# The experts' second product as three fp32r products of high and low parts

### What is the reference?

```python
def _L1_ffn_ref(x, router_w, w1, w2, w3):      # x 4 x 1024 x 128, 8 experts, hidden 341
    flat = x.reshape(-1, C)
    probs = jax.nn.softmax(flat @ router_w.T, axis=-1)
    topk_probs, topk_idx = jax.lax.top_k(probs, 2)
    topk_probs = topk_probs / (jnp.sum(topk_probs, axis=-1, keepdims=True) + 1e-09)
    gates = jnp.einsum('nk,nke->ne', topk_probs, jax.nn.one_hot(topk_idx, 8))
    h1 = jnp.einsum('nc,ehc->neh', flat, w1)
    h3 = jnp.einsum('nc,ehc->neh', flat, w3)
    h = jax.nn.silu(h1) * h3
    y = jnp.einsum('neh,ech->nec', h, w2)      # the product that is changed
    return jnp.einsum('ne,nec->nc', gates, y)
```

### What does the change do?

w2 is split once into a high part (fp32r, by ScalarE, beside the last three head projections) and a low part (the rest, by GpSimd, in place); each chunk has its own load semaphore. In each tile the turned hidden rows are copied as a high part by ScalarE, and VectorE subtracts to make the low part, where VectorE had made one copy. The second product is then high*high + high*low + low*high for each of the three chunks: nine fp32r matmuls instead of three fp32 ones. The two parts lie in the unused columns of lnT_hi and lnT_lo.

```diff
@@ -192,6 +192,8 @@
         x_hi, x_lo = ([part[:, b * P:(b + 1) * P] for b in range(2)] for part in (lnT_hi, lnT_lo))
 
         w2_s = [wq_s[0:CHUNK, :].rearrange("p (e c) -> p e c", c=C), wvD_s[0:CHUNK], xc[0:CHUNK, :].rearrange("p (e c) -> p e c", c=C)]
+        w2_hi = [wv_hi[0:CHUNK, :].rearrange("p (e c) -> p e c", c=C), ln1[0:CHUNK].bitcast(F32R), xt[0:CHUNK].bitcast(F32R)]
+        w2_lo = [raw.bitcast(F32R) for raw in w2_s]
 
         spare, used = probs[:].rearrange("p m n -> p (m n)"), [0]
 
@@ -206,7 +208,8 @@
         spent = v_ext[:].rearrange("p n c -> p (n c)")
         silu1 = [place(HID), spent[:, 0:HID]]
         hidden = [qk_sum[:, k * 3 * CHUNK:(k + 1) * 3 * CHUNK] for k in range(2)]
-        hiddenT = [qk_hi[:].bitcast(F32)[:, k * 3 * P:(k + 1) * 3 * P].rearrange("p (k n) -> p k n", n=P) for k in range(2)]
+        hiddenT_hi, hiddenT_lo = ([part[:, (2 + 3 * b) * P:(5 + 3 * b) * P].rearrange("p (k n) -> p k n", n=P) for b in range(2)]
+                                  for part in (lnT_hi, lnT_lo))
 
         y_in = probs[:].rearrange("p m n -> p (m n)").rearrange("p (h k n c) -> p h k n c", k=2, n=4, c=C)
         y_out = [place_of[:, 4 * h:4 * h + 4, :].rearrange("p n c -> p (n c)") for place_of in (t1[:], ln1[:], spent[:, 0:TILES * C].rearrange("p (n c) -> p n c", c=C), xt[:]) for h in range(2)]
@@ -216,7 +219,7 @@
         bank_c = [psum(f"bank_c{h}", [P, 512]) for h in range(2)]
 
 
-        loaded = {n: sem(f"{n}_loaded") for n in ("cst", "wqk", "wv", "attn", "router", "w2", "tok")}
+        loaded = {n: sem(f"{n}_loaded") for n in ("cst", "wqk", "wv", "attn", "router", "tok")}
         x_loaded, w13_loaded, w13_parts = sem("x_loaded"), sem("w13_loaded"), sem("w13_parts")
         consts_made, pool_made = sem("consts_made"), sem("pool_made")
 
@@ -281,7 +284,9 @@
         scattered = [sem(f"scattered{k}") for k in range(SLOTS8)]
         x_turned, x_hi_ready, x_lo_ready = sem("x_turned"), sem("x_hi_ready"), sem("x_lo_ready")
         h13_ready, silu_ready, hidden_ready = sem("h13_ready"), sem("silu_ready"), sem("hidden_ready")
-        hidden_turned, hiddenT_ready = sem("hidden_turned"), sem("hiddenT_ready")
+        hidden_turned, hiddenT_high, hiddenT_ready = sem("hidden_turned"), sem("hiddenT_high"), sem("hiddenT_ready")
+        w2_high, w2_low = sem("w2_high"), sem("w2_low")
+        w2_loaded = [sem(f"w2_loaded{c}") for c in range(3)]
         y_ready, y_kept = sem("y_ready"), sem("y_kept")
         y_loaded = [sem(f"y_loaded{h}") for h in range(HALVES)]
         y_added, y_scaled, y_turned = sem("y_added"), sem("y_scaled"), sem("y_turned")
@@ -327,12 +332,12 @@
                 load_x(i)
             last = IMAGES - 1
             sp.wait_ge(A[1].filled, A[1].full(last, "v"))
-            sp.dma_start(w2_s[2], w2T[:, 2]).then_inc(loaded["w2"], 16)
+            sp.dma_start(w2_s[2], w2T[:, 2]).then_inc(w2_loaded[2], 16)
             sp.wait_ge(wv_high, 3)
             sp.wait_ge(heads_made, 7)
-            sp.dma_start(w2_s[1], w2T[:, 1]).then_inc(loaded["w2"], 16)
+            sp.dma_start(w2_s[1], w2T[:, 1]).then_inc(w2_loaded[1], 16)
             sp.wait_ge(Cb[0].filled, Cb[0].full(last, "qsum"))
-            sp.dma_start(w2_s[0], w2T[:, 0]).then_inc(loaded["w2"], 16)
+            sp.dma_start(w2_s[0], w2T[:, 0]).then_inc(w2_loaded[0], 16)
 
             def load_rows(t, row):
                 k = t % SLOTS8
@@ -654,8 +659,10 @@
                 at_least(pe, y_kept, t)
                 for c in range(3):
                     rows = min(CHUNK, HID - c * CHUNK)
-                    last = mm(bank_c[1][:, 0:C], hiddenT[k % 2][0:rows, c, :],
-                              w2_s[c][0:rows, bass.ds(e, 1), :].rearrange("p a c -> p (a c)"), start=(c == 0), stop=(c == 2))
+                    hi, lo = hiddenT_hi[k % 2], hiddenT_lo[k % 2]
+                    for n, (h_part, w_part) in enumerate(((hi, w2_hi), (hi, w2_lo), (lo, w2_hi))):
+                        last = mm(bank_c[1][:, 0:C], h_part[0:rows, c, :], w_part[c][0:rows, bass.ds(e, 1), :].rearrange("p a c -> p (a c)"),
+                                  start=(c == 0 and n == 0), stop=(c == 2 and n == 2))
                 last.then_inc(y_ready, 1)
 
             experts = {}
@@ -687,7 +694,7 @@
             turn_x(1, 1)
             pe.wait_ge(w13_low, 2)
             pe.wait_ge(hidden_cleared, 1)
-            pe.wait_ge(loaded["w2"], 48)
+            pe.wait_ge(w2_low, 3)
             for t in range(FFN_TILES):
                 tile(t)
                 if t == 0:
@@ -754,6 +761,10 @@
                     act.wait_ge(c.filled, c.full(IMAGES - 1, "pv", K - 1))
                 nc.scalar.copy(w13_hi[:, part], w13_raw[:, part]).then_inc(w13_parts, 1)
 
+            def split_w2(c):
+                act.wait_ge(w2_loaded[c], 16)
+                nc.scalar.copy(w2_hi[c], w2_s[c]).then_inc(w2_high, 1)
+
             def keep_wv():
                 for h in range(2):
                     act.wait_ge(wv_turned, h + 1)
@@ -778,6 +789,8 @@
                     nc.scalar.activation(vh_hi[:, hd % RING, :], bank_s[hd % 2][:, :], ACT.Copy, scale=g_head[:, hd:hd + 1]).then_inc(vh_high, 1)
                     if i == IMAGES - 1 and hd in (1, 4):
                         split_w13(slice(4 * (hd // 4) * HID2, 4 * (hd // 4 + 1) * HID2))
+                    if i == IMAGES - 1 and hd >= 5:
+                        split_w2((2, 1, 0)[hd - 5])
 
             def keep_ln2T(i, h):
                 uses, bank = routing(i, h)
@@ -832,6 +845,11 @@
                 at_least(act, h13_ready, t - 1)
                 nc.scalar.copy(x_hi[k % 2], bank_a[1][:, 0:P]).then_inc(x_hi_ready, 1)
 
+            def high_hiddenT(t, k):
+                act.wait_ge(hidden_turned, t + 1)
+                at_least(act, y_ready, t - 1)
+                nc.scalar.copy(hiddenT_hi[k % 2][0:CHUNK], bank_c[0][0:CHUNK, 0:3 * P].rearrange("p (k n) -> p k n", n=P)).then_inc(hiddenT_high, 1)
+
             def keep_y(t, k):
                 act.wait_ge(y_ready, t + 1)
                 if not isinstance(t, int) or t >= SLOTS8:
@@ -844,6 +862,8 @@
                 silu(t, t % SLOTS8)
                 if t + 2 < FFN_TILES:
                     high_part(t + 2, (t + 2) % SLOTS8)
+                if t >= 1:
+                    high_hiddenT(t - 1, (t - 1) % SLOTS8)
                 if t >= 2:
                     keep_y(t - 2, (t - 2) % SLOTS8)
 
@@ -859,6 +879,7 @@
                     copy_ln2(last, 1)
                 if t == 8:
                     gate_exps(last)
+            high_hiddenT(FFN_TILES - 1, (FFN_TILES - 1) % SLOTS8)
             for t in (FFN_TILES - 2, FFN_TILES - 1):
                 keep_y(t, t % SLOTS8)
 
@@ -1254,17 +1275,17 @@
                 at_least(dve, hidden_turned, t - 1)
                 V.tensor_tensor(hidden[k % 2][:, 0:HID], silu1[k % 2], bank_s[k % 2][:, H13 + HID:H13 + HID2], ALU.mult).then_inc(hidden_ready, 1)
 
-            def keep_hiddenT(t, k):
-                dve.wait_ge(hidden_turned, t + 1)
-                at_least(dve, y_ready, t - 1)
-                V.tensor_copy(hiddenT[k % 2][0:CHUNK], bank_c[0][0:CHUNK, 0:3 * P].rearrange("p (k n) -> p k n", n=P)).then_inc(hiddenT_ready, 1)
+            def low_hiddenT(t, k):
+                dve.wait_ge(hiddenT_high, t + 1)
+                V.tensor_tensor(hiddenT_lo[k % 2][0:CHUNK], bank_c[0][0:CHUNK, 0:3 * P].rearrange("p (k n) -> p k n", n=P),
+                                hiddenT_hi[k % 2][0:CHUNK].bitcast(F32), ALU.subtract).then_inc(hiddenT_ready, 1)
 
             def tile(t):
                 multiply(t, t % SLOTS8)
                 if t + 2 < FFN_TILES:
                     low_part(t + 2, (t + 2) % SLOTS8)
                 if t >= 1:
-                    keep_hiddenT(t - 1, (t - 1) % SLOTS8)
+                    low_hiddenT(t - 1, (t - 1) % SLOTS8)
 
             low_part(0, 0)
             low_part(1, 1)
@@ -1293,7 +1314,7 @@
                     late_table()
                 if t == 18:
                     set_gates(last)
-            keep_hiddenT(FFN_TILES - 1, (FFN_TILES - 1) % SLOTS8)
+            low_hiddenT(FFN_TILES - 1, (FFN_TILES - 1) % SLOTS8)
 
 
             def add_first(h):
@@ -1337,6 +1358,10 @@
 
             def place_pad(e):
                 G.indirect_dma_start(xs_dram, bass.IndirectOffsetOnAxis(ap=pad_slots[:, e:e + 1], axis=0), pads[:, e, :], None).then_inc(pads_stored, 16)
+
+            def low_w2(n, c):
+                pool.wait_ge(w2_high, n + 1)
+                G.tensor_tensor(w2_lo[c], w2_s[c], w2_hi[c].bitcast(F32), ALU.subtract).then_inc(w2_low, 1)
 
             def image(i):
                 for n, which in ((1, None), (3, 0), (6, 1), (7, None)):
@@ -1352,7 +1377,12 @@
                         scatter_rows(i - 1, range(2 * hd, 2 * hd + 2))
                     elif i >= 1:
                         scatter_rows(i - 1, range(hd, hd + 1))
+                if i == IMAGES - 1:
+                    low_w2(0, 2)
+                    low_w2(1, 1)
                 rstds(i, 2)
```

(2 more changed lines are left out.)

### Where does the old version spend its time?

The page is one execution under the profiler, slowest core; times in us unless marked ns, Lnnn a source line. Parts: engine busy times, 40 slices in busy tenths (PEclk is TensorE's granted clock), DMA queues, the critical chain, the costliest instruction groups (busy, mean ns, idle before and its releaser), DMA issues.

```text
span 510.5 us, 9308 instructions
## 1 busy us (share of the span) xinstructions
PE 440.2 (86%) x2929; PEld 382.0 (75%) x2929; DVE 318.8 (62%) x871; ACT 193.5 (38%) x398; POOL 161.6 (32%) x168
## 2 busy tenths in 40 slices
PE   5888999998999998899964967989989889999657
PEld 2358867786767896568953857988978889999656
DVE  3981597556787656965576575758654545555346
ACT  3061342632434515337124413443333334444243
POOL 1000100001032431324323570337777744444400
PEclk9666999999899998999989888989999999999969
DMA  6900010000100000100001011112332222222197
GB/s 210 301 2 1 1 41 2 0 2 1 41 27 17 23 13 30 76 16 23 17 11 59 27 39 43 49 48 70 80 82 81 81 63 65 60 65 69 38 264 230
DMA packets 28869, 30.21 MB, mean 59 GB/s; under 512 B 5074, under 2 KB 24146, under 8 KB 28696
## 3 DMA queue, kind: packets, MB, share of 16 engines
q1 hardware_dynamic: 24248, 20.09, 13.9%
q0 software_dynamic: 4576, 9.53, 5.5%
HBM read 17.44 MB, written 12.16 MB: 58 GB/s over the span
## 4 chain that ended last, share of the span: by engine, by line
PE 65%; DVE 16%; issue 6%; DMA 5%; ACT 4%; POOL 3%; SPq 1%; POOLq 0%; DVEq 0%; ACTq 0%
PE bank_c L376 26%; PE bank_s L376 20%; PE bank_a L376 10%; PE bank_c L647 3%; DVE row_max_sb L903 2%; DVE values_sb L964 2%; DMA y_dram<-probs_sb 2%; POOL y_dram L1378 1%; DMA probs_sb<-xs_dram 1%; PE bank_a L626 1%; DVE v_ext_sb L896 1%; PE bank_a L418 1%; PE bank_c L447 1%; DVE ln_sb L936 1%; ACT qk_sum_sb L728 1%
## 5 line engine op out<-in xcount | busy, mean ns | idle before, releaser
L1335 POOL DMA_INDIRECT xs_dram<-ln_rows_sb,slots_sb x64 | 67.5, 1054 | 96.4 <-DVE slots_sb L1068 31.3
L1378 POOL DMA_INDIRECT y_dram<-probs_sb x71 | 68.0, 957 | 67.8 <-ACT probs_sb L839 61.1
L376 PE MATMUL bank_c<-v_ext_sb,probs_sb 128*128 128x129 f32 x512 | 62.7, 283 | 4.8 <-issue 3.5
L376 PEld LDWEIGHTS bank_c<-v_ext_sb,probs_sb 128*128 128x128 f32 x512 | 61.0, 199 | 6.7 <-issue 6.7
L778 ACT ACTIVATE values_sb<-bank_s,g_head_sb 128x1024 fp32r<-128x1024 f32 x32 | 35.3, 1115 | 75.2 <-PE bank_s L376 61.6
L1327 POOL TENSOR_TENSOR rstd_sb<-var_eps_sb,minus_half_sb 128x4 f32<-128x4 f32 x16 | 16.5, 1029 | 135.9 <-DVE var_eps_sb L930 135.9
L376 PE MATMUL bank_c<-values_sb,wp_hi_sb 128*128 128x256 f32 x256 | 55.4, 294 | 0.0
L376 PE MATMUL bank_s<-probs_sb,lnT_hi_sb 128*128 x142 | 52.2, 367 | 2.7 <-DVE lnT_lo_sb L1250 1.4
L903 DVE TENSOR_REDUCE row_max_sb<-bank_a 128x1 f32<-128x512 f32 x64 | 41.7, 684 | 13.4 <-PE bank_a L376 13.4
L376 PEld LDWEIGHTS bank_c<-values_sb,wp_hi_sb 128*128 128x128 f32 x256 | 43.7, 197 | 5.3 <-issue 4.4
L376 PE MATMUL bank_s<-probs_sb,lnT_lo_sb 128*128 x142 | 46.1, 324 | 0.0
(11 more groups left out here) (189 smaller groups left out, 899.1 us busy)
## 6 DMA issues: line engine op xcount, KB each, us to landing
probs_sb<-xs_dram SPq DMA_DIRECT2D x71, 66.0 KB, 2.0
probs_sb<-y_dram SPq DMA_DIRECT2D x16, 256.0 KB, 5.0
w_rest_sb<-in_w_dram SPq DMA_DIRECT2D x1, 2728.0 KB, 13.0
xc_sb<-in_x_dram SPq DMA_DIRECT2D x4, 512.0 KB, 3.3
y_dram<-probs_sb POOLq DMA_INDIRECT x71, 2.3
xs_dram<-ln_rows_sb,slots_sb POOLq DMA_INDIRECT x64, 2.3
xs_dram<-pads_sb SPq DMA_DIRECT2D x1, 528.0 KB, 7.6
wq_s_sb<-in_wq_dram SPq DMA_DIRECT2D x1, 512.0 KB, 3.8
```

The source lines that it names most:

```text
L376: return nc.tensor.matmul(bank, lhsT, rhs, start=start, stop=stop)
L1335: G.indirect_dma_start(xs_dram, bass.IndirectOffsetOnAxis(ap=slots[:, i, k:k + 1], axis=0), ln2x(i)[:, k // TILES, k % TILES, :], None).th ...
L1378: G.indirect_dma_start(y_dram, bass.IndirectOffsetOnAxis(ap=x_rows[k][:, C:C + 1].bitcast(I32), axis=0), y_rows[k], None).then_inc(scatter ...
```

### How fast was the old version?

| what | before |
|---|---|
| median of 3 runs | 515.69 us |
| profiled execution | 512.28 us, span 510.5 us |
| TensorE busy | 440.2 us, 86% of the span |
| VectorE busy | 318.8 us, 62% |
| ScalarE busy | 193.5 us, 38% |
| GpSimd busy | 161.6 us, 32% |
| granted TensorE clock, mean | 0.936 |
| TensorE on the chain that ended last | 65% |
| VectorE copy of the turned hidden rows, 114x384 | 71 times, 0.548 us each |
| VectorE product of the halves, 128x341 | 71 times, 0.51 us each |
| ScalarE copy of the result, 128x128 | 71 times, 0.267 us each |

### Did it help?

New time over old: 1.0311, so slower.

The changed kernel takes 531.58 us (median of 9 runs, 529.29 to 533.47) against 515.69 us: ratio 1.0311, 95% interval [1.0287, 1.0336], slower by 3.1% or 15.9 us. The forecast was 536 us.

What follows compares the result with a forecast made beforehand. TensorE was taken to bound the expert tiles and set the end: 515.7 + 23.4 (added matmul time) - 5 (idle time behind GpSimd's scatters) + 2 (split of w2) = 536 us, range 516 to 549.

Steps and rivals of the forecast that it cites:

- the time that comes back: In some 24 expert tiles GpSimd's scatters need 2.52 us against 2.04; longer tiles remove most of TensorE's idle time: -5 us.
- this floor: Second product on TensorE: a pass or matmul with 4-byte weights takes 0.11 us, which fewer columns don't lower.
- +0.33 us a tile: Second product on TensorE: nine matmuls at 0.11 us replace 0.66 us; times 71 tiles, +23.4 us.
- The start cost: Just before the first tile: the split of w2 ends on GpSimd after a normalisation, estimated at +2 us.
- The longer chain between the engines: Hidden rows' high part (ScalarE) and low part (VectorE): fits a 2.37 us tile; with faster matmuls holds it near 2.1 or above.
- only the moving columns count: Second product: fp32r weights load faster, product 0.54 us, kernel 509 us; chance 0.17, shared with no change.
- a narrow fp32r matmul costs 0.22 us: Second product: as dear as fp32 matmuls, 1.98 us a product, +94 us, kernel about 605 us; chance 0.15.

### Why was the prediction right in direction and size, and where a step missed?

The change replaces the three fp32 matmuls of each tile's second product, recorded as six passes, by nine fp32r matmuls, which carry high and low parts. The kernel went from 515.69 to 531.58 us; 536 us was forecast, range 516 to 549. The step that missed is the time that comes back where GpSimd holds the tiles.

**The main cause is the three additional matmuls per tile on TensorE, each at the price of its 128 columns of 4-byte weights, 0.11 us.** The prediction read this floor from the router's fp32 product, whose passes of 8 columns came every 0.106 us. It holds for fp32r: with half the moving columns (64 of w2's 128) the nine still came every 0.11 us and a tile still took 2.39 us; with half the weight columns (64 of the 128 hidden rows) they came every 0.06 us. The Trainium skill, page "TensorE: Matmul & The Clock Gate", section "LDWEIGHTS (loading the stationary operand)", states a load time of columns / 1.2 ns, regardless of rows. By it an estimate for 128 columns is 107 ns, and the trace agrees with its 0.11 us. The predicted +0.33 us a tile measured +0.34 us (2.39 against 2.05 us). That TensorE's load alone suffices was shown in the old kernel: with three more transposes per tile and nothing else it took 529.65 us, ratio 1.0289 [1.0244, 1.0334], against the change's 1.0311 [1.0287, 1.0336].

**The mis-sized term is what comes back: -5 was predicted, about -10 us measured.** The mechanism was named rightly: in tiles 10 to 33 GpSimd makes two indirect stores a tile at 1.26 us each, 2.52 us, more than TensorE needed. But its size was read from one window of 40 us, in which TensorE idled for 6.4 us. The whole of tiles 10 to 41 took 79.55 us, where 31 tiles of 2.05 us are 63.6: 16 us more than plain tiles need, 10.2 us of them idle on TensorE, the rest other work of its own and a short time of low clock. After the change they took 80.37 us, 0.8 more instead of 31 x 0.34 = 10.5, so 9.7 us came back. That GpSimd holds this stretch was shown by giving it eight more stores in the old kernel: it grew from 79.55 to 89.49 us, and the kernel by 9.6 us.

**The start cost was forecast at +2 us and measured +3.1 us, by another mechanism.** The prediction had the first tile wait for GpSimd's split of w2. But the split's last subtraction ended at 315.06 us, and TensorE began the first product at 317.47 us, when VectorE released it; in the old kernel it began 2.7 us after the first tile's transpose, which here would be 315.2 us (an estimate from both traces), so the wait for the split alone would have cost nothing. The traces show GpSimd's three subtractions (2.4 us each) holding up VectorE: an addition to 128x4 elements took 3.56 us instead of 0.17, and the last normalisation before the tiles 3.14 us instead of 1.11. That made the first tile 2.3 us longer, and 0.8 us came in the second at a granted clock of 0.50. With the subtractions made by VectorE in 3.65 us of its own waiting time, the first two tiles went from 6.83 back to 3.52 us and the kernel's ratio from 1.0311 to 1.0220 [1.0154, 1.0285], an interval that barely parts from the change's.

**The sum** with measured terms: 71 x 0.34 = 24.1, less 9.7 in tiles 10 to 41, plus 3.1 at the start gives 17.5 us, against 15.9 measured between the medians. Tiles 2 to 10 and 45 to 70 took 0.9 us less each than at 0.34 us a tile; with them the sum is 15.7 us. The low clock after tile 41 and a later first tile, both below, stand in no term, so part of this agreement is luck.

**The longer chain between the engines** (ScalarE's copy, then VectorE's subtraction, in place of one copy by VectorE) was said to fit into a tile of 2.37 us, and to hold a tile near 2.1 us or above if TensorE were faster. The first half holds: tiles 45 to 70 took 60.10 us, and 59.42 us in the old kernel with only the extra transposes. For the second half, with six products instead of nine (hidden's low part times w2's high part left out) tiles of 2.05 us were followed by tiles of about 2.27, and the kernel took 525.52 us, 11.1 us over the old kernel, which took 514.41 us when measured beside it: only about 5 of the 16 us came back. So the change would have lost even at six matmuls. A longer tile was forecast for this case and came, but that the chain makes it is not shown: what holds every second tile stays open, as no run isolated it and the profile names no releaser.

**The rivals.** One was that only the moving columns count, so that the nine matmuls take 0.54 us together and the kernel ends at 509 us; half the moving columns changed nothing. The other was that a narrow fp32r matmul costs 0.22 us, as an fp32 one does, so that the kernel ends at 605 us; they cost 0.11.

**Left open as well: two losses in the profiled executions.** Tile 0 began 3.5 us later in the changed kernel, with a lower clock, and the time was lost before the first new work. Yet the five profiled kernels that split w2 began it at 310.7 to 313.9 us, and the three that don't at 309.0 to 310.1 us, so that a part of it may belong to the change. And behind a wait for rows at tiles 38 to 41 the clock fell to 0.50 in all six kernels with a changed second product or more transposes, for 3.4 to 13.7 us, and did not fall there in the old kernel or with eight more stores.

### What carries over to other kernels?

Count matmuls by their weight columns before counting flops or moving columns: with 4-byte weights of 128 columns no matmul came faster than 0.11 us here, so three fp32r products, three such loads, replace an fp32 product of two, and at 128 moving columns nothing is won to pay for the third. Before multiplying a per-tile cost by the number of tiles, sort the tiles by the engine that paces them, and measure the slack over the whole stretch, start to start, not in one window. A large elementwise job put on an idle GpSimd stopped VectorE beside it here; look at what small VectorE operations take in the meantime.

### What did the runs show of the hardware?

- Half the weight columns of an fp32r matmul halved its spacing (0.11 to 0.06 us), half the moving columns left it at 0.11 us. An fp32r matmul of 256 columns took 0.12 us in the head projections, so up to there the moving side is nearly free.
- VectorE needed 1.22 us for the 114x1024 subtraction of SBUF operands that GpSimd did in 2.4 us. GpSimd's second subtraction ended at 311.6 us, and the 128x4 addition of VectorE that began at 308.06 us ended at the same time. Not every VectorE operation was held: while the first subtraction ran, from 306.85 us, the batch-norm aggregation at 307.64 us took 0.38 us, as in the old kernel.
- After a wait for a transfer the clock fell in some executions. At tile 41 of the changed kernel TensorE, which had been busy 39.61 of 40 us at clock 1.00, stood idle for 1.78 us; from 422 us its matmuls come 0.21 us apart instead of 0.11, at a granted clock of 0.50 (1.2 of 2.4 GHz) from 425 to 430 us. Timeline of TensorE:

```profile
421.43 0.30 PE L631 MATMUL bank_a<-cst_s_sb,probs_sb 128*128 128x128 f32 x1 [1.78 <-DMA probs_sb<-xs_dram]
...
422.25 0.41 PE L381 MATMUL bank_c<-ln_sb,lnT_hi_sb 114*128 x1
422.47 0.41 PE L381 MATMUL bank_c<-wvD_s_sb,lnT_hi_sb 114*128 x1
422.68 0.41 PE L381 MATMUL bank_c<-ln_sb,lnT_lo_sb 114*128 x1
```

  The kernel before idled there too (1.20 and 1.72 us, in tiles of 3.48 and 3.97 us) and kept clock 1.00. Tiles 41 to 45 of the changed kernel took 4.2 us more in this execution than the added matmuls account for (5.6 us less 4 x 0.34).
